# Loading a group's q and k with twelve DMAs of sixteen rows from two heads each, instead of sixteen DMAs of one head each

## What was changed

Before, a head had four DMAs: q high (16 rows), q high and low (32 rows), k high and low (32 rows), k high (16 rows); sixteen for a group. After, a DMA takes sixteen rows of two heads (0 and 2, or 1 and 3) of one part: three for q and three for k for either parity, twelve for a group, each 128 KB. Rows of 4 KB are moved in both, 1.5 MB for a group. With the two DMAs of the constant rows and the one of v, a group has 15 DMAs instead of 19 (and two of ones, on the first use of a slot); `LOADS`, the count to wait for, follows.

```diff
-LOADS = 16 * (4 * GH + 3) // NSL
+LOADS = 16 * (2 * 6 + 3) // NSL
...
     qs, ks = (d[n][bass.ds(b + g // NG, 1)].rearrange("o k c t -> (o k) c t") for n in ("qs", "ks"))
-    for h in range(GH):
-        head = g % NG * GH + h
-        r, c = 64 * (h % 2), slice(head * HS, (head + 1) * HS)
-
-        for dst, src in ((qg[r:r + HS, h // 2, :], qs[0, c]), (qg[r + HS:r + KR, h // 2, :], qs[:, c]),
-                         (kg[r:r + 2 * HS, h, :], ks[:, c]), (kg[r + 2 * HS:r + KR, h, :], ks[0, c])):
-            sp.dma_start(dst.bitcast(F32), src).then_inc(loaded, 16)
+    heads = slice(g % NG * GH * HS, (g % NG + 1) * GH * HS)
+    q_hi, q_lo, k_hi, k_lo = (t[part, heads].rearrange("(p e c) t -> e c p t", e=2, c=HS) for t in (qs, ks) for part in range(2))
+    for e in range(2):
+        rows = [slice(64 * e + n * HS, 64 * e + (n + 1) * HS) for n in range(3)]
+
+        for dst, src in ((qg[rows[0]], q_hi), (kg[rows[0], e::2], k_hi), (qg[rows[1]], q_hi), (kg[rows[1], e::2], k_lo),
+                         (qg[rows[2]], q_lo), (kg[rows[2], e::2], k_hi)):
+            sp.dma_start(dst.bitcast(F32), src[e]).then_inc(loaded, 16)
```

## What the kernel has to compute

```
q_lat = einsum('bhtd,hdl->bhtl', q, k_eff)              # scores from q and k
attn  = einsum('bhtl,bsl->bhts', q_lat, c_kv) / sqrt(hs)
attn  = softmax(where(causal_mask, -inf, attn))
ctx   = einsum('bhts,bsl->bhtl', attn, c_kv)
y     = einsum('bhtl,hld->bhtd', ctx, v_eff)
x = x + layernorm(y);  x = x + layernorm(mixture_of_experts(layernorm(x)))
```

## Baseline

| | |
|---|---|
| time, median of 3 (lowest to highest) | 1384.96 us (1384.59 to 1385.72) |
| the profiled execution: its own time | 1390.55 us |
| the profiled execution: span of the trace | 1388.9 us |
| TensorE busy | 1095.2 us, 79% |
| VectorE busy | 858.8 us, 62% |
| ScalarE busy | 640.2 us, 46% |
| GpSimd busy | 588.1 us, 42% |
| DMA, mean over the span | 137 GB/s |

### One profiled run, no edit

How to read it: one execution, slowest core, us unless ns; L and a number is a source line. 1 busy time by engine, 2 the same in 40 slices (tenths; PEclk the granted TensorE clock), 3 DMA queues, 4 the chain that set the end, 5 groups by cost and what they waited for, 6 DMA issues and landing times. The chain is left out here.

```text
span 1388.9 us, 24979 instructions
## 1 busy us (share of the span) xinstructions
PE 1095.2 (79%) x7713; PEld 827.1 (60%) x7713; DVE 858.8 (62%) x2044; ACT 640.2 (46%) x1111; POOL 588.1 (42%) x675
## 2 busy tenths in 40 slices
PE   5957199999999999999981542199999999999900
PEld 3523155555555555555540532199999999999900
DVE  5726188777777777767705863055555555555567
ACT  2620056555555555555672642044444444444444
POOL 4204045555454555545573677212222222322227
PEclk9978599999999999999996555599999999999965
DMA  4954124444444434443234423424244143241173
GB/s 145 378 210 141 51 88 143 146 145 145 145 146 145 145 139 145 142 146 124 93 145 131 159 73 118 159 100 153 64 171 171 45 171 121 90 170 46 45 257 121
DMA packets 93841, 189.92 MB, mean 137 GB/s; under 512 B 27604, under 2 KB 58596, under 8 KB 85508
## 3 DMA queue, kind: packets, MB, share of 16 engines
q1 hardware_dynamic: 82912, 163.09, 33.2%
q0 software_dynamic: 7680, 22.09, 4.6%
q10 hardware_dynamic: 3176, 3.84, 0.9%
HBM read 109.44 MB, written 79.02 MB: 136 GB/s over the span
## 5 line engine op out<-in xcount | busy, mean ns | idle before, releaser
L769 ACT ACTIVATE att_pt<-att_ps_s 128x1024 f32<-128x1024 f32 (+3 forms) x384 | 297.0, 814 | 237.2 <-PE att_ps_s L684 232.8
L798 DVE TENSOR_REDUCE att_pm<-att_ps_m 128x1 f32<-128x512 f32 (+1 forms) x512 | 308.4, 652 | 113.0 <-PE att_ps_m L651 63.9
L1505 ACT ACTIVATE moe_hf<-moe_ps_h,moe_b 128x256 f32<-128x256 f32 x288 | 134.1, 475 | 226.5 <-PE moe_ps_h L1461 222.1
L647 PE MATMUL att_ps_m<-att_k,att_q 128*128 128x512 f32 (+3 forms) x576 | 189.0, 393 | 11.5 <-DVE att_pm L793 10.1
L592 POOL TENSOR_SCALAR_AFFINE_SELECT att_pt<-att_pt 128x512 f32<-128x512 f32 x128 | 81.7, 638 | 252.5 <-ACT att_pt L769 252.5
L684 PE MATMUL att_ps_s<-att_q,att_k 128*128 128x512 f32 (+3 forms) x576 | 168.6, 383 | 17.4 <-DMA att_q<-att_mt 12.1
L1414 POOL DMA_INDIRECT ys<-moe_o,moe_home x72 | 74.2, 1031 | 184.6 <-DVE moe_o L1544 171.7
L684 PEld LDWEIGHTS att_ps_s<-att_q,att_k 128*128 128x128 f32 x576 | 92.3, 194 | 66.3 <-issue 26.9
L1538 DVE TENSOR_TENSOR moe_hTl<-moe_hf,moe_hTh 128x256 fp32r<-128x256 f32 x288 | 124.1, 431 | 9.9
L647 PEld LDWEIGHTS att_ps_m<-att_k,att_q 128*128 128x128 f32 x576 | 106.3, 198 | 38.6 <-issue 12.0
L582 POOL TENSOR_TENSOR att_rec<-att_sums,att_minus 128x16 f32<-128x16 f32 x33 | 95.9, 2907 | 55.8 <-ACT att_sums L755 55.8
(11 more groups left out here) (198 smaller groups left out, 2592.3 us busy)
## 6 DMA issues: line engine op xcount, KB each, us to landing
att_raw<-in_w SPq DMA_DIRECT2D x16, 1024.0 KB, 5.8
ws<-att_raw_hi SPq DMA_DIRECT2D x16, 1024.0 KB, 5.0
ws<-att_raw SPq DMA_DIRECT2D x16, 1024.0 KB, 7.0
moe_rows<-xs SPq DMA_DIRECT2D x38, 258.0 KB
weights_w_0h<-ws SPq DMA_DIRECT2D x8, 1024.0 KB
weights_w_0l<-ws SPq DMA_DIRECT2D x8, 1024.0 KB
att_q<-qs SPq DMA_DIRECT2D x44, 128.0 KB
att_k<-ks SPq DMA_DIRECT2D x44, 128.0 KB
```

The source lines that it names most:

```text
L647: ins = pe.matmul(out[:, end - keys:end], qg[slot][:, h // 2, i * P:(i + 1) * P], kg[slot][:, h, k0:k0 + keys], start=not whole, stop=not ...
L769: act.activation(pt[:, blk % NPT, 2 * p:2 * p + 2, off:CH], ps_s[k % 2][:, :, off:CH], ACT.Exp, scale=HS ** -0.5).then_inc(ex_done, 1)
L798: return dve.tensor_reduce(pm[:, g % 2, place, h:h + 1], src, AX.X, ALU.max)
L1505: act.activation(hf[:, f % NHB], ps_h[f % NHB][:], ACT.Relu, bias=b1[r][:, f:f + 1]).then_inc(hf_done, 1)
```

## Measured

The kernel now needs 3.8% less time.

The changed kernel takes 1332.27 us (median of 4, 1331.63 to 1332.75), the kernel before 1385.0 us (median of 4, 1384.59 to 1385.72). The ratio is 0.9617, with a 95% interval of 0.9605 to 0.9629: faster by 52.7 us. The forecast was 1338 us, with 1322 to 1352 us as its range.

The account below looks back on a forecast made before the run. TensorE sets the end from 860 us; the change acts where attention waits for its first groups. Savings of 7, 32.5, 1.7, 3 and 3 us, together 47, take 1384.96 to 1338 us; range 1322 to 1352, 8 cases in 10.

Parts of the forecast that it names:

- The stall in the projection: ScalarE issuing group 0's loads inside the projection: seventeen issues instead of 21, some 10 us instead of 17.36, 7 us saved.
- The wait ahead of group 0: TensorE standing still for 1.7 us at group 0, where attention waits for its first groups; forecast to go.
- The wait ahead of group 1: TensorE's 32.5 us before group 1's first maximum; forecast to go, with group 1 in before group 0's maxima are through.
- The lower clock behind the wait: The stretch behind the wait starts at a lower clock; a shorter halt was to give perhaps 3 us.
- The steady part: Loads three groups ahead, off the path; fewer queued bytes ahead of the small row transfers may give 3 us.
- The other side that the forecast named: New two-row pieces land on few engines, 1.5 MB at 52 GB/s, 10 us more for groups 1 and 2; slower: 0.04.

## Looking back

### Why the prediction was right in its number and wrong in three of its sizes

The main cause of the 52.7 us is how a DMA is dealt over the sixteen DMA engines. Before, the loads of 32 rows had a source with two as its outermost dimension (high part, low part) and ran on two engines: while only they were left, the DMA share was 0.13 and the rate 52 GB/s. The new ones have sixteen rows outermost, and the share is 1.10. That was the forecast's reading of the trace, and the runs show it from both sides. With the new twelve DMAs but two outermost the kernel took 1490.27 us, at 51 GB/s; with the old sixteen DMAs but sixteen rows outermost it took 1329.13 us, against 1385 before and 1332.27 after the change. The number of DMAs is not what pays. The Trainium skill, DMA: Bandwidth & Descriptors, section "Why a DMA increments its semaphore by 16 and not by 1", says that the number of engines is the largest up to sixteen that divides the outermost sizes of both sides; the shares of 0.13 and 1.10 agree with it.

Point by point:

- **The stall in the projection, forecast 7 us less: right.** ScalarE issues group 0's loads there and was held 17.36 us; after the change 10.66, so 6.7 less.
- **The wait ahead of group 0, forecast to go: right.** It was 1.7 us.
- **The wait ahead of group 1, forecast to go as well: this step failed.** It fell from 32.5 to 14.3 us, a gain of 18.2. The step was that 1.5 MB at 397 GB/s take 4 us, so that issuing sets the pace and group 1 is in before group 0's maxima are through. It missed in two ways. First, it took the rate of stores from 128 partitions for loads into sixteen: sixteen engines that write sixteen neighbouring partitions moved 124 to 149 GB/s, each busy all the time. Second, it counted only group 1's q and k. They did land in time, at 124.5 us, 0.6 us before group 0's maxima were through; but the semaphore counts group 1's `v` as well, and its 1024 packets of 272 bytes came through only by 138.9 us, between the q and k packets that SyncE had queued for group 2. With the same DMAs written to sixteen partitions eight apart the rate was 186 to 241 GB/s, `v` had landed at 124.9 us, the wait was gone and the kernel took 1317.85 us, 14.4 less (on another occasion, on which the kernel before was 1.1 us faster). What the changed kernel would take with `v` issued first, or with group 2 held back, was not measured. The Trainium skill, SBUF — State Buffer, section "Door 1: The DMA port swizzle", has four neighbouring partitions share a port of 27.2 GB/s: an estimate from that page is 109 GB/s for sixteen neighbours on four ports and 218 for partitions eight apart, on eight. The runs bear out the direction; most stretches measured somewhat more than 109 for neighbours, and where the two differ the measurement decides.
- **The lower clock behind the wait, forecast 3 us: no gain at all.** From the first product of group 1 to the first scores it took 13.0 us before (166.77 to 179.8) and 13.1 after (139.45 to 152.5), and the granted clock was at its lower level (0.50) for most of it in both; the halt of 14.3 us that was left still ended in it. Without the halt, in the run with partitions apart, the clock was 1.00 from 124 to 136 us, and this part took 10.9 us (126.5 to 137.4).
- **The steady part, forecast 3 us: mis-sized, it gave 27.** With the new loads for the first three groups alone the kernel took 1359.23 us, 27.0 us above the changed one. The forecast called those loads off the path, since they run three groups ahead. So they do, but the four small transfers that carry the next group's row maxima are issued on the same queue behind them, and the next group's scores wait for those. With the old loads issuing the four took about 5 us instead of 2.65, their packets moved only when the last packet of the loads had, and TensorE halted 1.4 us on average at the turn of a group, 16.9 us over twelve turns. In six of fourteen stretches the clock then fell to its lower level for a while (mean 0.95), and the products of such a stretch took 1.6 us longer (34.15 against 32.6), together 9. Eleven groups in a row took 34.6 to 37.3 us instead of 33.4. In the kernel with all twelve loads on two engines these halts grew to as much as 10.2 us, which shows that they come from the loads.

The errors had opposite signs: 14.3 us too much at the wait ahead of group 1 and 3 at the clock, 24 too little in the steady part. 47 us were forecast and 52.7 came. The number was good by luck in these parts; the mechanism, two engines against sixteen, was right, and three of its sizes were not.

The other side that the forecast named, all 1.5 MB of a group on two engines at about 1405 us, is what the run with two outermost did. It took 1490.27 us: the forecast priced the start only, and there too the steady part cost most. TensorE's halts for the row maxima came to 86.7 us there, against 16.9 before.

### What to carry to other kernels

Read the DMA share where nothing but the transfers in question is left. Here a share of two sixteenths at 26 GB/s an engine came of an outermost dimension of two, and putting sixteen rows outermost cured it; that may only need another order of the contracted rows. A share of 1 at a low rate said that the deal was right and the destination narrow; spreading the partitions of one DMA cured that. Price a wait by everything that its semaphore counts, the small last load too, and by what other queues give the same engines at that time. And look for what is issued behind a transfer that nothing waits for: here a prefetch three groups ahead held up four transfers of 8 KB, and curing it gained 27 us, more than the 18 us at the large wait that the profile showed first.

### What was not expected of the hardware

- Sixteen engines busy all the time moved 130 GB/s into sixteen neighbouring partitions, 8 GB/s each, and 190 GB/s into partitions eight apart. A 4 KB packet of these loads took 0.49 us (median) with neighbours and 0.16 to 0.27 us with partitions apart. With loads of 32 neighbouring rows mixed with loads of sixteen the rate was 165.
- Where two queues loaded at once, each into sixteen neighbours, they got 142 GB/s together while they wrote different halves of SBUF, and 108 while they wrote the same half (one stretch of 5 us in one trace each).
- A load of 1024 packets of 272 bytes took 15 us while another queue moved 4 KB packets over the same engines into neighbouring partitions, and 5 us where those packets went to partitions eight apart.
- A halt of TensorE of 1.39 us at clock 1.00 was followed by 3 us of full work at 0.51. Other halts of the same length were followed by none (the stretch from 310.30 us, with a wait of 1.5 us, has a mean clock of 1.00). What decides between them was not found.
- Issuing a load of 128 KB on a queue that was not held up took 0.45 us into neighbouring partitions and 0.61 us into partitions eight apart.
